# Layer 2's gathered experts: up products as three one-pass half products, halves made on VectorE, four weight buffers

## The diff under test

In layer 2's experts, each fp32 up product becomes three products of fp32r halves (high x high, high x low, low x high) added up in PSUM. VectorE makes the halves of the next expert's input and weights, between the first and the second multiply of the current expert. The turn of the next expert moves from behind the second up step to behind the first. The weights get four buffers in the same memory, each filled again four experts later. The loops over pairs of experts are written out for this layer.

```diff
--- before.py
+++ after.py
@@ -146,6 +146,8 @@
         XN = sb("XN", [P, 2, D])
         XTB = sb("XTB", [P, 2, P])
         QTB = sb("QTB", [P, 2, P])
+        XHL1 = under("XHL1", 0, 4 * CAP[1])
+        assert 4 * CAP[1] <= 4 * 8 * KMAX
         PR = sb("PR", [P, 4, 8 * KMAX])
         PT = sb("PT", [P, 5, P])
         XH = sb("XH", [P, 2, P], F32R)
@@ -174,6 +176,10 @@
         XH3 = H3[:, 2 * SPLIT3:2 * SPLIT3 + 2 * CAP[3]].rearrange("p (k n) -> p k n", k=2)
         WL3 = WL[:, :].rearrange("p (k n) -> p k n", k=2)
         XL3 = XSL[:, :].rearrange("p (k n) -> p k n", k=2)
+        SPLIT1 = 2 * HID[1] * P
+        W1S = WS[:, :, :].rearrange("p k n -> p (k n)").rearrange("p (q n) -> p q n", q=4)
+        WHL1 = XAL[:, 0:4 * SPLIT1].rearrange("p (k a n) -> p k a n", k=2, a=2)
+        X1HL = XHL1[:, :].rearrange("p (k a n) -> p k a n", k=2, a=2)
         ident = CN[:, C_ID:C_ID + P]
         ones = CN[:, C_ONE:C_ONE + P]
         before = CN[:, C_TRI:C_TRI + P]
@@ -206,6 +212,7 @@
 
         zero_made, slots_clear, r_idx, scattered = sem("zero_made"), sem("slots_clear"), sem("r_idx"), sem("scattered")
         ws_in, xs_in, y_out = ([sem(f"{n}{k}") for k in range(2)] for n in ("ws_in", "xs_in", "y_out"))
+        w1_in = [sem(f"w1_in{q}") for q in range(4)]
         xs_blank, ids_set, ids_ready, rows_copied = sem("xs_blank"), sem("ids_set"), sem("ids_ready"), sem("rows_copied")
         xs_turned, xts_ready, y_made, ys_ready = sem("xs_turned"), sem("xts_ready"), sem("y_made"), sem("ys_ready")
         y_back = [sem(f"y_back{b}") for b in range(B)]
@@ -218,6 +225,7 @@
 
         e_up, e_act, e_mul, e_down, e_acc = sem("e_up"), sem("e_act"), sem("e_mul"), sem("e_down"), sem("e_acc")
         w3_hi, w3_split, x3_hi, x3_split = sem("w3_hi"), sem("w3_split"), sem("x3_hi"), sem("x3_split")
+        w1_hi, w1_split, x1_hi, x1_split = sem("w1_hi"), sem("w1_split"), sem("x1_hi"), sem("x1_split")
         w2_halves, x2_halves = sem("w2_halves"), sem("x2_halves")
         up_halves, t_split = sem("up_halves"), sem("t_split")
         t_in, t_up, t_act, t_mul, t_tr, t_ev, t_out, t_upd = (sem(n) for n in (
@@ -293,7 +301,7 @@
 
         def turn_at(l):
 
-            return max(1, STEPS[l] - 3)
+            return 0 if l == 1 else STEPS[l] - 3
 
         def steps_of(l):
 
@@ -369,6 +377,9 @@
 
             def expert_weights(l, e, k):
                 n = WCOLS[l]
+                if l == 1:
+                    sp.dma_start(W1S[:, e % 4, :], ew[l].rearrange("(e p) n -> p e n", p=P)[:, e, :]).then_inc(w1_in[e % 4], 16)
+                    return
                 sp.dma_start(WS[:, k, 0:n], ew[l].rearrange("(e p) n -> p e n", p=P)[:, e, :]).then_inc(ws_in[k], 16)
 
             def expert_slots(l, e, k):
@@ -379,8 +390,8 @@
             def sparse_experts(l):
                 G = len(GROUPS[l])
                 g0 = GROUP0[l]
-                for k in range(2):
-                    expert_weights(l, k, k)
+                for e in range(4 if l == 1 else 2):
+                    expert_weights(l, e, e)
                 sp.wait_ge(scattered, 16 * 2 * T * (ROUND[l] + 1))
                 for k in range(2):
                     expert_slots(l, k, k)
@@ -393,10 +404,17 @@
                             sp.wait_ge(xs_turned, E * ROUND[l] + e + 1)
                             sp.wait_ge(ids_ready, E * ROUND[l] + e + 1)
                             expert_slots(l, e + 2, k)
-                        if more:
+                        if l == 3 and more:
                             sp.wait_ge(y_made, g0 + (e + 1) * G)
                             expert_weights(l, e + 2, k)
-                in_expert_pairs(sp, pair)
+                        if l == 1 and e + 4 < E:
+                            sp.wait_ge(y_made, g0 + (e + 1) * G)
+                            expert_weights(l, e + 4, k)
+                if l == 1:
+                    for e0 in range(0, E, 2):
+                        pair(e0)
+                else:
+                    in_expert_pairs(sp, pair)
 
             def outputs_back(l):
                 for q in range(2):
@@ -825,8 +843,8 @@
                         pe.wait_ge(x3_split, e + 1)
                         pe.wait_ge(w3_split, e + 1)
                     elif n == 0:
-                        pe.wait_ge(xts_ready, E * r + e + 1)
-                        pe.wait_ge(ws_in[k], 16 * (E // 2 * r + (e - k) // 2 + 1) if isinstance(e, int) else 8 * (e - k) + 16 * (E // 2 * r + 1))
+                        pe.wait_ge(x1_split, e + 1)
+                        pe.wait_ge(w1_split, e + 1)
                     wait(pe, e_mul, n0 + e * N + n - 1)
                     cols = slice(before * P, (before + tiles) * P)
                     if l == 3:
@@ -838,9 +856,12 @@
                             op = mm(acc, WL3[:, k, w:w + P], XH3[:, k, cols], start=False, stop=True)
                         op.then_inc(e_up, 1)
                         return
-                    rhs = XTS[:, k, cols]
-                    mm(PS[:, q, 0:tiles * P], WS[:, k, c * P:(c + 1) * P], rhs, start=True, stop=True)
-                    mm(PS[:, 2 + q, 0:tiles * P], WS[:, k, (H + c) * P:(H + c + 1) * P], rhs, start=True, stop=True).then_inc(e_up, 1)
+                    for bank, w in ((q, c * P), (2 + q, (H + c) * P)):
+                        acc = PS[:, bank, 0:tiles * P]
+                        mm(acc, WHL1[:, k, 0, w:w + P], X1HL[:, k, 0, cols], start=True, stop=False)
+                        mm(acc, WHL1[:, k, 0, w:w + P], X1HL[:, k, 1, cols], start=False, stop=False)
+                        op = mm(acc, WHL1[:, k, 1, w:w + P], X1HL[:, k, 0, cols], start=False, stop=True)
+                    op.then_inc(e_up, 1)
 
                 def down(e, k, n):
                     g, tiles, before, c = steps[n]
@@ -849,8 +870,9 @@
                     if c == 0:
                         wait(pe, ys_ready, g0 + e * G + g - 1)
                     for j in range(tiles):
+                        w_down = W1S[:, e % 4, :] if l == 1 else WS[:, k, :]
                         op = mm(PS[:, 4 + (k * G + g) % 2, j * P:(j + 1) * P], HS[:, q, j * P:(j + 1) * P],
-                                WS[:, k, (2 * H + c) * P:(2 * H + c + 1) * P],
+                                w_down[:, (2 * H + c) * P:(2 * H + c + 1) * P],
                                 start=(c == 0 and j == 0), stop=(c == H - 1), skip_group_check=True)
                     if c == H - 1:
                         op.then_inc(y_made, 1)
@@ -868,7 +890,11 @@
                                 down(e0, 0, N - 1)
                     down(e0 + 1, 1, N - 1)
                 turn(0, 0)
-                in_expert_pairs(pe, pair)
+                if l == 1:
+                    for e0 in range(0, E, 2):
+                        pair(e0)
+                else:
+                    in_expert_pairs(pe, pair)
 
             for j in range(CHUNKS[0]):
                 keys(0, j)
@@ -1307,7 +1333,7 @@
             def split_expert(e):
 
                 k = e % 2
-                pool.wait_ge(ws_in[k], 16 * (E // 2 * ROUND[3] + e // 2 + 1))
+                pool.wait_ge(ws_in[k], 16 * (e // 2 + 1))
                 w = WS[:, k, 0:SPLIT3]
                 g.tensor_copy(WH3[:, k, :], w).then_inc(w3_hi, 1)
                 pool.wait_ge(w3_hi, e + 1)
@@ -1761,6 +1787,22 @@
                     dve.wait_ge(x3_hi, e + 1)
                     v.tensor_tensor(XL3[:, k, :], XTS[:, k, :], XH3[:, k, :], ALU.subtract).then_inc(x3_split, 1)
 
+                def split_weights1(e, k):
+
+                    dve.wait_ge(w1_in[e % 4], 16 * (e // 4 + 1))
+                    w = W1S[:, e % 4, 0:SPLIT1]
+                    v.tensor_copy(WHL1[:, k, 0, :], w).then_inc(w1_hi, 1)
+                    dve.wait_ge(w1_hi, e + 1)
+                    v.tensor_tensor(WHL1[:, k, 1, :], w, WHL1[:, k, 0, :], ALU.subtract).then_inc(w1_split, 1)
+
+                def split_input1(e, k):
+
+                    dve.wait_ge(xts_ready, e + 1)
+                    x_e = XTS[:, k, 0:CAP[1]]
+                    v.tensor_copy(X1HL[:, k, 0, :], x_e).then_inc(x1_hi, 1)
+                    dve.wait_ge(x1_hi, e + 1)
+                    v.tensor_tensor(X1HL[:, k, 1, :], x_e, X1HL[:, k, 0, :], ALU.subtract).then_inc(x1_split, 1)
+
                 def pair(e0):
                     more = not (isinstance(e0, int) and e0 == E - 2)
                     for k in range(2):
@@ -1772,9 +1814,18 @@
                                 numbers(e0 + k, k)
                             if l == 3 and n == turn_at(l) and (k == 0 or more):
                                 split(e0 + k + 1, 1 - k)
+                            if l == 1 and n == turn_at(l) and (k == 0 or more):
+                                split_input1(e0 + k + 1, 1 - k)
+                                split_weights1(e0 + k + 1, 1 - k)
                 if l == 3:
                     split(0, 0)
-                in_expert_pairs(dve, pair)
+                if l == 1:
+                    split_weights1(0, 0)
```

(5 more changed lines are left out.)

## What the kernel has to compute

```python
def _L1_ffn_ref(hidden_states, Wr, norm_w, Wg, Wu, Wd, f_norm, fWg, fWu, fWd):
    ...                                    # x: 2048 x 128; E = 8; F = 256
    probs = jax.nn.softmax(x @ Wr, axis=-1)
    w_topk, e_topk = jax.lax.top_k(probs, TOP_K)
    ...                                    # pos: the token's slot within its expert
    buf = jnp.zeros((E, CAPACITY, H), x.dtype).at[e_flat, pos].set(x_rep, mode='drop')
    h = _rms(buf, norm_w[:, None, :])
    gate = jax.nn.gelu(jnp.einsum('ech,ehf->ecf', h, Wg), approximate=False)
    up = jnp.einsum('ech,ehf->ecf', h, Wu)
    buf_out = jnp.einsum('ecf,efh->ech', gate * up, Wd) + buf
    exp_out = buf_out[e_flat, jnp.minimum(pos, CAPACITY - 1)]
    ...                                    # weighted sum of a token's two experts; fallback on overflow
```

## Baseline

| | before |
|---|---|
| median of 3 runs | 1063.77 us (1062.14 to 1071.71) |
| the profiled execution's own time | 1060.16 us |
| its span | 1058.4 us |
| TensorE matmuls busy | 845.1 us (80%) |
| VectorE busy | 559.8 us (53%) |
| ScalarE busy | 441.6 us (42%) |
| GpSimd busy | 400.8 us (38%) |

### Its profile

The page is one execution under the profiler, slowest core; times in us unless marked ns, Lnnn a source line. Parts: engine busy times, 40 slices in busy tenths (PEclk is TensorE's granted clock), DMA queues, the critical chain, the costliest instruction groups (busy, mean ns, idle before and its releaser), DMA issues.

```text
span 1058.4 us, 16656 instructions
## 1 busy us (share of the span) xinstructions
PE 845.1 (80%) x5174; PEld 670.3 (63%) x5174; DVE 559.8 (53%) x1417; ACT 441.6 (42%) x1053; POOL 400.8 (38%) x395
## 2 busy tenths in 40 slices
PE   5989997999979867499399996599799950089991
PEld 3768875999857644268156665478577740089991
DVE  4078874455438773021568887434488862033334
ACT  3655554666546434136234443222555520044440
POOL 2334442111113437357234344400434445726651
PEclk9899998999999958599679999699799985589996
DMA  9720000000030001142400000000000001112314
GB/s 323 230 80 1 0 1 1 1 0 0 1 149 1 2 5 51 42 142 84 131 1 1 0 0 1 1 1 0 1 1 1 1 0 35 58 62 93 106 54 130
DMA packets 31961, 47.43 MB, mean 45 GB/s; under 512 B 3591, under 2 KB 22363, under 8 KB 31140
## 3 DMA queue, kind: packets, MB, share of 16 engines
q1 hardware_dynamic: 27556, 39.57, 11.5%
q0 software_dynamic: 4352, 7.18, 2.1%
HBM read 29.57 MB, written 18.94 MB: 46 GB/s over the span
## 4 chain that ended last, share of the span: by engine, by line
PE 64%; issue 12%; DVE 11%; POOL 6%; ACT 5%; DMA 3%; ACTq 0%; SPq 0%; POOLq 0%; DVEq 0%
PE PS L582 12%; PE PS L553 9%; PE PS L565 4%; PE PS L852 4%; PE PS L710 3%; PE PS L502 3%; POOL slots L1330 2%; PE PS L789 2%; PE PS L688 2%; POOL SM L1182 2%; PE PS L690 2%; PE PS L689 2%; PE PS L699 2%; PE PS L556 2%; PE PS L842 1%
## 5 line engine op out<-in xcount | busy, mean ns | idle before, releaser
L1245 POOL TENSOR_TENSOR PR<-PR,RI 128x616 f32<-128x616 f32 (+1 forms) x112 | 136.8, 1221 | 262.1 <-DVE RI L1479 262.1
L582 PE MATMUL PS<-VW,PT 128*128 128x128 f32 (+5 forms) x1120 | 155.5, 286 | 18.7 <-ACT PT L987 12.3
L582 PEld LDWEIGHTS PS<-VW,PT 128*128 128x128 f32 (+2 forms) x1120 | 135.4, 193 | 42.9 <-DVE ST L1440 16.1
L1456 DVE TENSOR_REDUCE MX<-PS 128x8 f32<-128x616 f32 (+1 forms) x112 | 89.4, 799 | 96.1 <-PE PS L553 56.4
L985 ACT ACTIVATE PT<-PS 128x512 f32<-128x512 f32 x112 | 66.8, 596 | 164.3 <-PE PS L569 164.3
L553 PE MATMUL PS<-G,XTB 128*128 (+3 forms) x320 | 113.8, 464 | 2.2 <-DVE PR L1467 2.1
L1770 DVE TENSOR_TENSOR HS<-PS,GS 128x384 f32<-128x384 f32 (+2 forms) x80 | 41.8, 530 | 113.4 <-ACT GS L1119 113.4
L1346 POOL DMA_INDIRECT made<-YS,ID x72 | 71.3, 991 | 79.8 <-ACT YS L1130 56.8
L1473 DVE TENSOR_REDUCE RS<-PR 128x8 f32<-128x616 f32 (+1 forms) x112 | 88.8, 792 | 10.3 <-ACT PR L993 6.3
L993 ACT ACTIVATE PR<-PR 128x616 f32<-128x616 f32 (+1 forms) x112 | 81.0, 723 | 26.3 <-DVE PR L1467 19.9
L1330 POOL DMA_INDIRECT slots<-RW,IX x64 | 62.5, 977 | 48.3 <-issue 48.3
(11 more groups left out here) (216 smaller groups left out, 1760.5 us busy)
## 6 DMA issues: line engine op xcount, KB each, us to landing
WS<-in_ew SPq DMA_DIRECT2D x8, 768.0 KB, 4.4
made<-XS SPq DMA_DIRECT2D x2, 2048.0 KB, 17.9
AW<-in_aw SPq DMA_DIRECT2D x2, 2048.0 KB, 7.6
RW<-made SPq DMA_DIRECT2D x16, 256.0 KB, 5.0
WS<-in_ew SPq DMA_DIRECT2D x8, 384.0 KB, 3.3
slots<-XS SPq DMA_DIRECT2D x1, 2580.0 KB, 22.5
XS<-slots SPq DMA_DIRECT2D x8, 322.5 KB, 3.2
slots<-XS SPq DMA_DIRECT2D x1, 2064.0 KB, 14.1
```

The costliest lines, as they stand in the source:

```text
L582: op = mm(acc, PT[0:m, c, :], VW[0:m, batch_of(t), hf * 5 + c, :], start=(hf == 0 and c == 0), stop=end)
L1245: g.tensor_tensor(p, p, RI[:, q, :].unsqueeze(2).to_broadcast([P, 8, KEYS[l]]), ALU.mult).then_inc(prob_ready, 1)
L1456: v.tensor_reduce(mx, scored(q), AX.X, ALU.max).then_inc(max_ready, 1)
```

## Expected

TensorE was taken to bound layer 2's experts before the change; afterwards splits and waits for landing writes outweigh 7 us of cheaper products, three pairs losing 0.5 to 1.5 us each: about +3.5 us, 1067 us, range 1059 to 1074.

## Timing with the edit

The edit cost 0.64% of the run time.

The changed kernel takes 1071.86 us (median of 20 runs, 1068.17 to 1076.96), the kernel before 1063.67 us (median of 20 runs, 1061.33 to 1071.71). The ratio is 1.0064, 95% interval 1.0047 to 1.0082: slower by 0.64%, about 6.8 us. The ratio goes by all runs; the medians alone lie 8.2 us apart, because the runs of the kernel before are skewed: 14 of the 20 lie under 1064.5 us, the others reach up to 1071.71.

What follows compares the result with a forecast made beforehand.

Steps and rivals of the forecast that it cites:

- the expected loss, 3.5 us: Whole kernel: three pairs of layer 2's experts lose 0.5 to 1.5 us each, the last less; about +3.5 us.
- TensorE bounds this stage before the change: Layer 2's gathered experts, 465 to 477 us: TensorE busy 11.75 of 12.00 us at a granted clock of 1.00.
- The saving of 1.8 us per pair: Layer 2's up steps: four steps per pair get shorter, saving 1.8 us if TensorE stays the bound.
- six in 1.28 us: One up step: six one-pass products of 512 columns take 1.28 us, against 1.72 us for four two-pass records.
- the 7 us forecast: Layer 2's up steps: cheaper products save 7 us over four pairs of experts, if TensorE stays the bound.
- way to the other side (1058 us): Strongest contrary case: splits and landings fit, TensorE stays full, most of 7 us arrives, 1058 us; no separate chance given.
- VectorE's 2.2 us of splits per expert: VectorE in layer 2: splitting input and weights takes 0.40 and 0.68 us per operation, 2.2 us per expert.
- they stand at a costly place: Splits ahead of VectorE's second multiply: next up step starts 4.1 us later, TensorE has 2.6 us other work; pair 12.5 us.
- The loop of 13.5 us: Layer 2's experts: numbers, splits, up, turn, down, output copy, four writes and 2 us landing form a loop of about 13.5 us.
- a pair lose 0.5 to 1.5 us: Layer 2's pairs of experts: three pairs lose 0.5 to 1.5 us each, the last one less.
- the first input's split paid back: Start of layer 2's experts: the first input's split costs 1.1 us, paid back by the cheaper first up step.
- The landing of about 2 us: GpSimd's expert output writes: they take 2 us to land, as part of the loop with numbers and splits.

## Looking back

### Why the prediction was right in sign and low in size

The prediction was 1067 us with a range of 1059 to 1074 us; the kernel took 1071.86 us against 1063.67 us before, a ratio of 1.0064 (1.0047 to 1.0082). The range held it; the expected loss, 3.5 us, was half of the measured 6.8 us.

**The main cause.** VectorE copies an expert's slot numbers into one of two buffers, and must wait until the output writes of two experts before have landed. In the kernel before that wait was already there (1.03 us) and cost nothing, as TensorE needed nothing soon that stood behind it. The change put the splits of the next expert's input and weights behind it, and TensorE's next product waits for the splits. That closes a loop of four writes, landing, numbers, splits, up, turn, down, output copy and the next writes. With four buffers for the numbers, and nothing else changed, the kernel took 1066.95 us, a ratio of 1.0008 (0.9983 to 1.0032): the loss fell from 6.8 to 0.8 us, and a pair of experts from 14.5 and 15.1 us to 12.2 us.

**TensorE bounds this stage before the change: right.** It was busy 11.75 us of 12.00 (one pair). After the change it is busy 12.39 of 15.10 us, and the chain of waits runs through the writes.

**The saving of 1.8 us per pair: too high.** The prediction took a one-pass product as half of a two-pass record, six in 1.28 us. They start 0.23 us apart, the first two about 0.32 us, and a whole up step took 1.48 us where the two-pass form took 1.72. TensorE's busy time in a pair fell from 11.75 us before to 10.61 and 10.52 us in the kernel with four number buffers, which kept the full clock: about 1.2 us per pair. Four pairs of that are 5 us and not the 7 us forecast, on most of which the prediction's way to the other side (1058 us) rests. The Trainium skill, page "FP8 and Floating Point Precision", section "TensorE Precision Notes", says that true FP32 takes four passes through the array. The traces fit that, with 0.86 us for one fp32 product of 512 columns (two records) before and 0.23 us for one pass after.

**VectorE's 2.2 us of splits per expert: right**, 2.26 us measured. So was the step that they stand at a costly place, ahead of the second multiply, where the prediction gave a pair 12.5 us without the wait (its terms for that place add up to 4.0 us, not the 4.1 it wrote). With four number buffers, so without the wait, a pair took 12.2 us: the splits leave TensorE idle for 1.6 us of it, which uses up what the shorter products save. With the weights split two experts ahead as well, the same VectorE work came with pairs of 11.4 us and a stage (last scatter to last write) of 60.55 us, against 63.71 us before; the kernel took 1063.28 us, a ratio of 0.9981 (0.9954 to 1.0009), so the time alone does not show the gain.

**The loop of 13.5 us: right in size, under-used and one term short.** The prediction wrote this loop down but let a pair lose 0.5 to 1.5 us. The first two pairs lost 2.4 and 3.0 us, the third 0.7 us, and the first output write came 0.6 us later, where the prediction had the first input's split paid back. Taken as the rule and not as the worst case, 13.5 us would have given 1.4 us for each of the first two pairs; the rest is TensorE's clock. After an idle spell of 2.19 us it was granted 0.53 from 477.8 to 481.4 us: the up step took 2.55 us in place of 1.48 and the turn 0.85 in place of 0.43, 1.5 us on the loop. In the pair before it was granted 0.50 from 464.6 to 467.6 us: the turn took 0.85 us and the down product 1.72 in place of 0.90, 1.2 us. In the third pair an idle spell of 1.99 us was followed by a granted clock of 1.00, and that pair, which also has one turn less on the loop, took 12.60 us. Less those 1.2 and 1.5 us the first two pairs come to about 13.3 and 13.6 us, close to the 13.5 of the loop. The prediction had no term for the clock.

**What the prediction did not see: the slots load.** It spoke of the turn, which the change moved ahead of the second up step, only as something that TensorE does. The turn needs a slots load that starts only when the numbers are out of the slot buffer, so this load stands behind the numbers' wait too. In the changed kernel it is hidden: the load issued at 475.75 us lands 2.6 to 3.3 us later, and the turn starts at 480.44 us, right behind the up step. It shows as soon as the splits are taken away. With two-pass products and no splits at all, but the early turn, the four weight buffers and the written-out loops kept, pairs took 13.2 us and the kernel 1071.19 us (ratio 1.0047): here the chain goes from the landing of writes over the numbers to the slots load of 3.12 us and to the turn. With the halves made for two experts only, so that VectorE's cost is nearly gone, the kernel came to 1064.92 us (1.0003) and no further, and again the slots load stood in the chain. To take the splits alone out of the wait is no cure either: with the numbers copied behind the splits the kernel was slower still, 1077.05 us (1.0122), as the slots load then came later.

**The landing of about 2 us: right.** The chain has 2.24 to 2.65 us from the issue of the write that ended the wait to its landing. The Trainium skill, page "DMA: Bandwidth & Descriptors", section "Anatomy of one DMA — SWDGE (gpsimd) path", gives about 2.0 us of fixed cost for such a transfer, most of it the receipt of the written data. The trace is a little above.

**What stays open.** The early turn, the four weight buffers and the written-out loops were measured together, 2.35 us in the stage; the chain points to the turn, but no run had one of the three alone. By the run times that kernel lost 2.9 to 7.1 us, and what it lost outside the stage is not explained. What makes the clock fall after one idle spell of about 2 us and not after another is not shown either.

### What to carry to other kernels

Before new work goes behind an instruction in an engine's order, look at what that instruction waits for: a wait that costs nothing now becomes part of the path as soon as something urgent stands behind it, here through the same engine (the splits) and, once those are gone, through a buffer that it frees (the slots load). A buffer that is given back only when a transfer has landed should have enough copies for the time of the transfer; here two more buffers of a few columns took back 6 of 6.8 us. Moving an operation earlier, as the turn here, pulls the deadlines of all its inputs earlier too, so follow each of them back to the transfer that brings it.

### What the runs showed of the hardware

A short stall of TensorE can cost more than its length. In the changed kernel an idle spell of 2.19 us was followed by a granted clock of 0.53 for 3.6 us (about the lower of its two levels, 1.2 and 2.4 GHz). After one of 1.97 us the clock held for 1.5 us and was then 0.50 for 3.0 us; after one of 1.99 us it stayed at 1.00. In the kernel with four number buffers, idle spells of 1.0 us, one in each pair, left it at 1.00. At the full clock one-pass products of 512 columns start 0.23 us apart, two-pass records 0.43 us: a little more than half.
